# The first layer's scan: softplus summed six steps earlier, four state buffers, two B buffers on GpSimd

## The edit

The two buffers freed on one side and taken on the other are of the same size (`dbu_pool` 3 to 2, `hs` 3 to 4). The next group's delta rows take their turn of `b_ps` at step 1.5 instead of 4.5, abs and exp follow at steps 1 and 2, the logarithm is written to `b_ps` in a turn of its own ("l", at 4.5) instead of in place, and VectorE's sum reads it there, before the scan of step 4 instead of behind that of step 10; GpSimd's product with u moves from behind step 10 to behind step 4 with it. GpSimd makes its B products six steps ahead instead of three, and their loads are asked for six steps ahead instead of four. ScalarE starts on the transposed B products four steps ahead instead of three. TensorE takes the `b_ps` turns before the transposition back, and the sum of a group's first step is put off by one step.

```diff
@@ -195,6 +195,8 @@
     PROD_BUFS = 4
     C_BUFS = 4
     PE_TAPS = 4
+    STATES = 4
+    POOL_BUFS = 2
     ON_TURN = (2, 5, 8, 11, 14)
     TURNED = len(ON_TURN)
 
@@ -240,8 +242,8 @@
         work = sb("work", [C, 4, T])
         split = sb("split", [C, 2, T], BF16)
         dbu = sb("dbu", [C, 2, T])
-        dbu_pool = sb("dbu_pool", [C, 3, T])
-        hs = sb("hs", [C, 3, T])
+        dbu_pool = sb("dbu_pool", [C, POOL_BUFS, T])
+        hs = sb("hs", [C, STATES, T])
         cs = sb("cs", [C, C_BUFS, T])
         prod = sb("prod", [C, PROD_BUFS, T])
         b_cols = sb("b_cols", [C, DIRS, PIECES * 2, 4, TURNED])
@@ -649,7 +651,7 @@
         def scan_stage():
 
             st = Stage(nc, "l0c", [
-                "split_even", "split_odd", "c_0", "c_1", "c_2", "c_3", "b_0", "b_1", "b_2",
+                "split_even", "split_odd", "c_0", "c_1", "c_2", "c_3", "b_0", "b_1",
                 "v_ready", "v_copied", "abs_done", "exp_done", "ln_done", "delta_done", "du_done",
                 "b_ready", "dbu_done", "dbu_pool_done", "da_done", "scan_done",
                 "carried", "prod_done", "y_done", "y_kept",
@@ -657,18 +659,19 @@
             b_ps, da_ps, y_ps = banks[:, 0:2, :], [banks[:, 2:4, :], banks[:, 4:6, :]], banks[:, 6:8, :]
             split_loaded = [st["split_even"], st["split_odd"]]
             c_loaded = [st[f"c_{n}"] for n in range(C_BUFS)]
-            b_loaded = [st[f"b_{n}"] for n in range(3)]
+            b_loaded = [st[f"b_{n}"] for n in range(POOL_BUFS)]
             S = G * N
             ON_POOL = (1, 7, 12)
             ON_DVE = N - len(ON_POOL) - TURNED
-            FETCH = 4
-            V_AT = 4.5
+            FETCH = 6
+            V_AT = 1.5
+            L_AT = 4.5
             T_AT = 13.5
-            LEAD = 3
-            SOFT_AT = 5
-            SUM_AT = 10
+            LEAD = 4
+            SOFT_AT = 1
+            SUM_AT = 4
             KEEP_AT = 4
-            AHEAD = 3
+            AHEAD = 6
             LAG = 4
 
             def on_pool(s):
@@ -687,6 +690,7 @@
             pool_steps = [s for s in range(S) if on_pool(s)]
             turns = sorted([(s, "b", s) for s in dve_steps]
                            + [(N * g + V_AT, "v", g + 1) for g in range(G - 1)]
+                           + [(N * g + L_AT, "l", g + 1) for g in range(G - 1)]
                            + [(N * g + T_AT, "t", g + 1) for g in range(-1, G - 1)])
 
             def turns_between(lo, hi):
@@ -721,16 +725,16 @@
             def dbu_of(s):
                 if on_turn(s):
                     return flat(da_ps[s % 2])
-                return dbu_pool[:, (pool_until[s] - 1) % 3, :] if on_pool(s) else dbu[:, (dve_until[s] - 1) % 2, :]
+                return dbu_pool[:, (pool_until[s] - 1) % POOL_BUFS, :] if on_pool(s) else dbu[:, (dve_until[s] - 1) % 2, :]
 
             with nc.Block() as block:
                 @block.sync
                 def _(sp):
                     def load_b(s):
                         at = pool_until[s] - 1
-                        if at >= 3:
-                            sp.wait_ge(st["scan_done"], pool_steps[at - 3] + 1)
-                        sp.dma_start(dbu_of(s), row_of(s // N, s % N)).then_inc(b_loaded[at % 3], 16)
+                        if at >= POOL_BUFS:
+                            sp.wait_ge(st["scan_done"], pool_steps[at - POOL_BUFS] + 1)
+                        sp.dma_start(dbu_of(s), row_of(s // N, s % N)).then_inc(b_loaded[at % POOL_BUFS], 16)
 
                     def load_split(g):
                         if g >= 2:
@@ -790,11 +794,13 @@
                     def b_ps_free(at):
 
                         if at == 0:
-                            pe.wait_ge(st["v_copied"], 1)
+                            pe.wait_ge(st["delta_done"], 1)
                             return
                         key, what, n = turns[at - 1]
                         if what == "v":
                             pe.wait_ge(st["v_copied"], n + 1)
+                        elif what == "l":
+                            pe.wait_ge(st["delta_done"], n + 1)
                         elif what == "t":
                             pe.wait_ge(st["du_t_kept"], n + 1)
                         else:
@@ -802,6 +808,8 @@
 
                     def take(at):
                         key, what, n = turns[at]
+                        if what == "l":
+                            return
                         b_ps_free(at)
                         if what == "v":
                             delta_rows(n)
@@ -826,11 +834,14 @@
                     for at in turns_between(-N, 1):
                         take(at)
                     for s in range(S + LAG):
+                        for at in turns_between(s + 1, s + 2):
+                            take(at)
                         if s + 1 < S and on_turn(s + 1):
                             turn_back(s + 1)
-                        for at in turns_between(s + 1, s + 2):
-                            take(at)
-                        if s >= LAG:
+                        n = (s - LAG) % N
+                        if s >= LAG and n == 1:
+                            sum_y(s - LAG - 1)
+                        if s >= LAG and n != 0:
                             sum_y(s - LAG)
 
                 @block.scalar
@@ -855,11 +866,13 @@
                            .then_inc(st["exp_done"], 1)
 
                     def soft_ln(g):
+
                         act.wait_ge(st["exp_done"], g + 1)
-                        act.activation(delta[:, g % 2, :], delta[:, g % 2, :], ACT.Ln, bias=1.0)\
-                           .then_inc(st["ln_done"], 1)
-
-                    soft = (soft_abs, soft_exp, soft_ln)
+                        if g >= 1:
+                            act.wait_ge(st["dbu_done"], dve_until[N * (g - 1) + int(L_AT)])
+                        act.activation(flat(b_ps), delta[:, g % 2, :], ACT.Ln, bias=1.0).then_inc(st["ln_done"], 1)
+
+                    soft = (soft_abs, soft_exp)
 
                     def decay(s):
                         g, n = s // N, s % N
@@ -874,7 +887,7 @@
                     def carry_on(s):
                         end = 0 if pieces[s // N][0] >= 2 else T - 1
                         act.wait_ge(st["scan_done"], s + 1)
-                        act.activation(carry[:, s % N:s % N + 1], hs[:, s % 3, end:end + 1], ACT.Copy)\
+                        act.activation(carry[:, s % N:s % N + 1], hs[:, s % STATES, end:end + 1], ACT.Copy)\
                            .then_inc(st["carried"], 1)
 
                     def keep_du_t(g):
@@ -897,12 +910,14 @@
                         key, what, n = turns[at]
                         if what == "v":
                             copy_v(n)
+                        elif what == "l":
+                            soft_ln(n)
                         elif what == "t":
                             keep_du_t(n)
 
                     act.preload_act_table_set(TABLES)
                     copy_v(0)
-                    for f in soft:
+                    for f in (*soft, soft_ln):
                         f(0)
                     decay(0)
                     for at in turns_between(-N, 1):
@@ -932,7 +947,7 @@
                 def _(dve):
                     def soft_sum(g):
                         dve.wait_ge(st["ln_done"], g + 1)
-                        dve.scalar_tensor_tensor(delta[:, g % 2, :], du[:, g % 2, :], 0.0, delta[:, g % 2, :],
+                        dve.scalar_tensor_tensor(delta[:, g % 2, :], du[:, g % 2, :], 0.0, flat(b_ps),
                                                  ALU.max, ALU.add).then_inc(st["delta_done"], 1)
 
                     def times_b(s):
@@ -966,6 +981,8 @@
                             times_b(s + 1)
                         if n == KEEP_AT and g >= 1:
                             keep_y(g - 1)
+                        if g + 1 < G and n == SUM_AT:
+                            soft_sum(g + 1)
                         dve.wait_ge(st["da_done"], s + 1)
                         if on_pool(s):
                             dve.wait_ge(st["dbu_pool_done"], pool_until[s])
@@ -973,18 +990,16 @@
                             dve.wait_ge(st["dbu_back"], turn_until[s])
                         else:
                             dve.wait_ge(st["dbu_done"], dve_until[s])
-                        if s >= 3:
-                            dve.wait_ge(st["prod_done"], s - 2)
-                            dve.wait_ge(st["carried"], s - 2)
+                        if s >= STATES:
+                            dve.wait_ge(st["prod_done"], s - STATES + 1)
+                            dve.wait_ge(st["carried"], s - STATES + 1)
                         first = g % PIECES == 0
                         if not first:
                             dve.wait_ge(st["carried"], s - N + 1)
-                        dve.tensor_tensor_scan(ordered(hs[:, s % 3, :], g), ordered(decay_of(s), g),
```

(7 more changed lines are left out.)

## What the kernel has to compute

```python
delta = softplus(einsum('bkrl,kdr->bkdl', dts, dt_w) + dt_b)
A = -exp(A_logs)
def step(h, inp):                       # over the positions
    u_t, d_t, B_t, C_t = inp
    dA = exp(d_t[..., None] * A)
    h = dA * h + (d_t * u_t)[..., None] * B_t[:, :, None, :]
    return h, einsum('bkdn,bkn->bkd', h, C_t)
_, ys = lax.scan(step, h0, (uT, dT, BT, CT))
```

## Where the time went without the edit

| what | value |
|---|---|
| time, median of 3 runs | 12693.5 us (12686.48 to 12695.29) |
| the profiled execution | 12688.98 us, span 12687.3 us |
| VectorE (DVE) busy, whole span | 8781.1 us, 69% |
| GpSimd (POOL) busy, whole span | 7239.8 us, 57% |
| ScalarE (ACT) busy, whole span | 6301.7 us, 50% |
| TensorE (PE) busy, whole span | 9885.8 us, 78% |
| in a stretch of the scan, 1500 to 1600 us | PE 75.63, DVE 86.92, ACT 65.11, POOL 86.81 us of 100; granted TensorE clock 0.93 |

### Its profile

How to read it: one execution, slowest core, us unless ns; L and a number is a source line. 1 busy time by engine, 2 the same in 40 slices (tenths; PEclk the granted TensorE clock), 3 DMA queues, 4 the chain that set the end, 5 groups by cost and what they waited for, 6 DMA issues and landing times. The chain is left out here.

```text
span 12687.3 us, 126991 instructions
## 1 busy us (share of the span) xinstructions
PE 9885.8 (78%) x40424; PEld 5091.9 (40%) x40424; DVE 8781.1 (69%) x6806; ACT 6301.7 (50%) x12188; POOL 7239.8 (57%) x3732
## 2 busy tenths in 40 slices
PE   6777776777777677777767777767788989897997
PEld 3333333333333333333323333333233333336997
DVE  5886887688688688768858868875566658572112
ACT  4665664566566366556636656656534333340000
POOL 3884885588488288768828848860045637460000
PEclk8998998899899889889979989988889989898998
DMA  3553553455455355445535545540032323221001
GB/s 119 186 187 135 187 188 133 155 188 184 139 185 187 105 184 186 161 161 186 183 108 186 185 140 185 187 161 18 22 93 78 101 85 95 87 82 42 2 1 54
DMA packets 519463, 1665.83 MB, mean 131 GB/s; under 512 B 72976, under 2 KB 110832, under 8 KB 517368
## 3 DMA queue, kind: packets, MB, share of 16 engines
q1 hardware_dynamic: 463448, 1505.83, 34.7%
q0 software_dynamic: 55296, 151.07, 4.0%
HBM read 1542.11 MB, written 114.31 MB: 131 GB/s over the span
## 5 line engine op out<-in xcount | busy, mean ns | idle before, releaser
L1010 POOL TENSOR_TENSOR s_prod<-s_hs,s_cs 128x1024 f32<-128x1024 f32 x2048 | 4796.3, 2360 | 950.6 <-PE p_banks L821 696.0
L821 PE MATMUL p_banks<-s_prod,s_ident 128*128 128x512 f32 x8192 | 3903.0, 613 | 14.9 <-DVE s_pad_y L954 5.1
L871 ACT ACTIVATE p_banks<-s_work,s_a_neg 128x1024 f32<-128x1024 f32 x1408 | 1570.5, 1115 | 1627.0 <-DVE s_hs L982 1611.4
L821 PEld LDWEIGHTS p_banks<-s_prod,s_ident 128*128 128x128 f32 x8192 | 1605.3, 200 | 1657.6 <-issue 1503.4
L1697 POOL DMA_INDIRECT s_corners<-corner_table,s_index x1152 | 1178.7, 1023 | 1727.1 <-issue 1199.0
L982 DVE TENSOR_TENSOR_SCAN s_hs<-p_banks,s_carry,s_dbu 128x1024 f32<-128x1024 f32 x768 | 1778.7, 2333 | 0.1
L945 DVE TENSOR_TENSOR s_dbu<-s_work,p_banks 128x1024 f32<-128x1024 f32 x1024 | 1228.9, 1200 | 740.9 <-PE p_banks L767 740.8
L893 ACT ACTIVATE s_gate<-s_gate,s_b_cols 128x128 f32<-128x128 f32 x5120 | 1616.3, 386 | 0.3
L1002 POOL TENSOR_TENSOR s_dbu_pool<-s_dbu_pool,s_work 128x1024 f32<-128x1024 f32 x384 | 1021.5, 2660 | 767.7 <-DVE s_work L961 767.7
L785 PE MATMUL p_banks<-s_ident,s_gate 128*128 128x128 f32 x5120 | 758.7, 296 | 783.4 <-ACT s_gate L893 559.9
L785 PEld LDWEIGHTS p_banks<-s_ident,s_gate 128*128 128x128 f32 x5120 | 632.9, 153 | 1255.0 <-ACT s_gate L893 846.1
(11 more groups left out here) (256 smaller groups left out, 12414.2 us busy)
## 6 DMA issues: line engine op xcount, KB each, us to landing
s_cs<-bc_rows SPq DMA_DIRECT2D x2048, 512.0 KB, 3.9
s_dbu_pool<-bc_rows SPq DMA_DIRECT2D x384, 512.0 KB, 4.8
s_split<-bc_parts SPq DMA_DIRECT2D x384, 64.0 KB, 3.3
s_x<-x_after_layer SPq DMA_DIRECT2D x48, 512.0 KB, 5.8
s_corners<-corner_table,s_index POOLq DMA_INDIRECT x1152
corner_table<-s_corners SPq DMA_DIRECT2D x8, 2178.0 KB
s_u<-x SPq DMA_DIRECT2D x32, 512.0 KB, 5.9
gate_kept<-s_gate SPq DMA_DIRECT2D x32, 512.0 KB, 2.6
```

Source lines behind the costliest of these rows:

```text
L821: last = pe.matmul(y_ps[:, j, :], ident[:, :], prod[:, s % PROD_BUFS, half_of(j)], start=(n == 0), stop=(n == N - 1))
L871: act.activation(decay_of(s), delta[:, g % 2, :], ACT.Exp, scale=a_neg[:, k * N + n:k * N + n + 1]).then_inc(st["da_done"], 1)
L1010: pool.tensor_tensor(prod[:, s % PROD_BUFS, :], hs[:, s % 3, :], cs[:, s % C_BUFS, :], ALU.mult)\
```

## Timing with the edit

The kernel now needs 6.8% less time.

The changed kernel takes 11825.6 us (median of 4 runs, 11822.9 to 11831.9) against 12690.0 us before: a ratio of 0.9319, 95% interval 0.9303 to 0.9336, or 864 us less.

What follows compares the result with a forecast made beforehand. VectorE was taken as nearly the bound, held back by one wait of 5.8 us a group; less 1.0 kept back, 128 x (5.8 - 1.0) = 614 us, so 12693.5 - 614 = about 12080 us, range 11970 to 12300.

Steps and rivals of the forecast that it cites:

- the first wait: In the scan, VectorE stands still 5.23 us before its B products while TensorE's transposition of GpSimd's late product holds the PSUM pair.
- the 741 us before the B products: VectorE's idle time before its B products, 5.8 us a group, ended by TensorE; 741 us would go if all went.
- 1 us a group: In the scan, about 1 us a group left for VectorE and GpSimd waiting on each other's buffers.
- 614: Predicted saving in us from VectorE's wait before its B products: 128 x (5.8 - 1.0).
- VectorE's 49.5 us a group: VectorE's need per 16-step group: scans and products 46.9 us, plus softplus' sum and the output's keep, about 1.3 us each.
- the fourth state buffer: In the scan, with products six ahead, it lets GpSimd fall behind a step or two without stopping the scan; no size given.
- the logarithm's turn: The logarithm in PSUM takes the shared pair for about 2.5 us while VectorE scans; no wait expected from it.
- The feared wait: TensorE stands before the logarithm's turn, delaying sums and GpSimd over 6 us a group: about 12760 us; chance of slower 0.04.

## Looking back

### Why the prediction was too high

**What the change removed.** The main cause of the 864 us is that VectorE, which sets the pace of the scan, no longer stands still at two places: before its B products (740.9 us in the kernel before, 47.1 us after) and before it keeps a group's output (219.8 us, then 43.3 us). Moving softplus of the next group forward is enough for both: with that move alone, and nothing else of the change, the kernel before goes from 12691.9 to 11953.0 us, 739 us less, and the two waits are 112.9 and 46.0 us. The prediction's reading of the first wait was right: in the kernel before, GpSimd's product with u came after step 10, its transposition held the PSUM pair that the B products share, and VectorE stood still for 5.23 us in the stretch that was read.

**The step that failed: the sum counted one wait.** The prediction took the 741 us before the B products as all that could go, and from it kept back 1 us a group. It left out the 219.8 us before the output's keep, which lay in four smaller groups of the trace, one for each direction. The change moves the delta rows' turn on TensorE from step 4.5 to 1.5, and so out from ahead of the sum that VectorE waits for. With that turn alone moved, the kernel before takes 12502.0 us, 190 us less, and this wait falls to 45.4 us.

**The sum as it came out.** Waits before the B products 694 us less (the prediction allowed 614), waits before the keep 176 us less (allowed: none), idle time before the scans 59 us more, VectorE's busy time 55 us less (8781.1 to 8726.5, of which 26 us are the shorter softplus sum, 182.3 to 156.0; allowed: none): 866 us, which is the difference of the two spans, 12687.3 and 11821.2. The row of the sum in the kernel before:

```profile
L935 DVE SCALAR_TENSOR_TENSOR s_work<-s_work 128x1024 f32<-128x1024 f32 x128 | 182.3, 1425 | 106.4 <-ACT s_work L859 106.4
```

The prediction kept 128 us back for waits on each other's buffers. In total that term came out near, at 106 us, but by luck: 47 us of the 741 are still there, nearly all at the starts of the 8 stages, where the change does nothing, and the waits before the scans grew by 59 us, under half of what was kept back.

**VectorE's 49.5 us a group was not a floor.** The prediction reckoned that VectorE needs 49.5 us a group. That came from adding the rows' durations. In the changed kernel a group of 26 instructions takes 47.48 us, in which VectorE is busy 47.34 us. Its records overlap where it runs without a break, as here, where the scan's record begins 0.09 us before the product's ends:

```profile
1169.46 1.20 DVE L960 TENSOR_TENSOR s_dbu<-s_work,p_banks 128x1024 f32<-128x1024 f32 x1
...
1170.57 2.35 DVE L999 TENSOR_TENSOR_SCAN s_hs<-s_gate,s_carry,p_banks 128x1024 f32<-128x1024 f32 x1
```

A scan of 2.33 us at 1172.83 us is followed by the next instruction at 1175.07, 2.24 us later. That is some 0.09 us for each of 26 instructions, 2.2 us a group. Here the sum of durations lies above the time that the group took; it is no floor for it.

**The parts are not a sum.** Moving GpSimd's B products from three to six steps ahead takes away much of the same wait in another way: alone in the kernel before it gives 269 us and cuts the wait before the B products to 430 us, since the B product of step 12 no longer stands in front of the product with u. With everything but the early softplus the changed kernel takes 12138.7 us, 553 us less than before. Early softplus alone gives 739 us, so the two together, 1292, are well over the 864 measured. From early softplus alone to the whole change the span falls by another 125 us: 66 us of them are wait before the B products, 41 us VectorE's busy time, 15 us idle time before the scans.

**The buffers and the logarithm's place.** The prediction held that the fourth state buffer would let GpSimd fall behind for a step or two, and expected no wait from the logarithm's turn; it gave no price for leaving out either. In the kernel before, early softplus needs neither. In the changed kernel both carry weight. With three states and three B buffers it takes 12114.7 us, 289 us more: TensorE waits near 3.8 us in each group at the logarithm's turn in both kernels, but with three states GpSimd and then the scans feel it, and the idle time before the scans is 340.6 us instead of 68.7. With the logarithm in place, written back to SBUF as in the kernel before, it takes 12442.4 us, 617 us more, because VectorE's softplus sum then takes 5.74 us on average instead of 1.22. The Trainium skill, page "SBUF — State Buffer", section "Who interferes with whom", says that a VectorE instruction with two SBUF inputs contends with a GpSimd instruction that reads SBUF. The traces agree: 1.22 us with one operand in PSUM, 6.38 us in a stretch with both in SBUF beside a busy GpSimd. In the kernel before the same sum started 0.24 us ahead of a GpSimd product, took 1.37 us, and the product took 3.35 us instead of 2.35.

**The feared wait came, and was covered.** The prediction's strongest way to the slower side was TensorE standing at the logarithm's turn and holding up the sums and GpSimd, for over 6 us a group. It does stand there, for 3.89 us in the group read and 480 us in all, but GpSimd's idle time before its C products still fell from 950.6 to 224.1 us, and VectorE's idle time before its scans grew by 59 us only.

**What stays open.** TensorE's new order is not needed: without it the changed kernel takes 11789.8 us, 36 us less. ScalarE's start four steps ahead instead of three was not tried alone, nor was the fourth state without the change from three B buffers to two. So it is not shown which parts give the last 125 us over early softplus alone, which parts give the half of the 553 us that the six steps ahead leave unexplained (TensorE's order alone gives 13 us), nor which part makes the fourth state necessary; the run with three states only shows the chain by which it acts.

### What to carry to other kernels

Add up every wait of the engine that sets the pace, the small groups too, before putting a ceiling on a gain: here 220 of 961 us lay in four small rows. Ask of each wait whether it recurs in every group or stands at the ends of a stage, where a change of the steady schedule leaves it. When engines take a shared buffer or a list in a fixed order, ask of each turn what it waits for and what stands behind it, and have what it waits for made earlier. Parts that cure the same wait do not add, and what one part can do without can be needed beside others: a buffer or an operand's place is to be judged in the schedule in which it will run.

### What the runs showed of the hardware

In the changed kernel with the logarithm in place, VectorE's softplus sum has both tensor operands in SBUF and starts beside a busy GpSimd. It did not get in between GpSimd's instructions: started at 1510.47 us, during a product that ended at 1511.17, it lasted through two more that followed without a gap and ended 1.08 us after the second. GpSimd had paused there because its next product waited 7.07 us for TensorE. Over 128 such sums the median is 6.38 us.

In these runs, who paid depended on who started first. With early softplus alone in the kernel before, the sum has both operands in SBUF too but stands behind a scan, and in this stretch it starts 0.31 us ahead of a GpSimd product:

```profile
1521.75 1.20 DVE L935 SCALAR_TENSOR_TENSOR s_work<-s_work 128x1024 f32<-128x1024 f32 x1
...
1522.06 3.11 POOL L1010 TENSOR_TENSOR s_prod<-s_hs,s_cs 128x1024 f32<-128x1024 f32 x1 [0.93 <-PE p_banks L821]
```

The sum takes 1.22 us on average there (155.6 us for 128), and GpSimd pays: its product takes 3.11 us here, and its C products 2408 ns on average instead of 2360.

A single operand in PSUM removed both prices. In the changed kernel the sum takes 1219 ns with it and 5742 ns without. With the old places of softplus and the B products six steps ahead, the sum takes 1196 ns and GpSimd's C products 2360 ns with the operand in PSUM (the changed kernel with the old places), 1733 and 2395 ns with both in SBUF (the kernel before with the B products six ahead); these two kernels differ in other parts too. That GpSimd's B products took 2660 ns on average in the kernel before and 2364 ns after does not show it: with the logarithm in place the changed kernel has 2361 ns.
